# Layer-norm bias carried by shifted rows and weights, a second edge mask buffer, and an own order for the first four graph steps

### What is the reference?

```python
# layer 0: graph attention over all 2048 nodes (every core does all of them)
h = relu(layernorm(x)) ; h = h @ W0
e = leaky_relu(s1[:, None] + s2[None, :], 0.2)
e = where(adj > 0, e, -9e15)
x = x + elu(softmax(e, axis=1) @ h)
# layer 1: 8-head attention, own 256 target rows against all 2048 source rows
h_source = relu(layernorm(x))
hs = layer_norm(h_source, ln1_scale, ln1_bias) ; hs = where(nodemask == 1, hs, 0)
k = hs @ Wk + bk                      # a masked row gives k = bk
v = hs @ Wv + bv
ctx = softmax(where(adj != 0, q @ k.T, NEG)) @ v
# then ctx @ Wo + bo, a residual, a layer norm, gelu(ht @ W1) @ W2, and x + that
```

### What was edited?

- The normalised rows get the node mask added to them (`less_bmean + node` on GpSimd, one more operation per tile): an unmasked row is then z + 1, a masked one 0. The weights become scale * W + lift, with lift = (sum over inputs of (bias - scale) * W) / 256 for each output column. As z sums to 0 over its 256 elements, (z + 1) times these weights is z * scale * W + bias * W.
- So the bias matmuls, `nodes`, `k_bias`, `bias_rows`, `biases` and their two transfers go. bk is a per-partition bias of the ScalarE copy of the keys, now two instructions of 256 columns instead of one of 512. The values are copied plainly, on ScalarE instead of VectorE.
- The lifted weights are made by two VectorE operations of 512 columns, and split in high and low by one operation each on ScalarE and VectorE per half, in steps 2 and 3.
- `edge_mask` has two buffers.
- Steps 0 to 3 of the graph layer are written out on VectorE and ScalarE. From step 4 on, `low_weights(s, 0)` goes ahead of `mask_scores(s + 2)` on VectorE.
- `wq`, `target_rows` and `targetT` have memory of their own in the graph layer, and the query projection writes bank 1 of `pt`; the waits of the first weight copies for it go.

```diff
@@ -308,22 +297,19 @@
             for t in range(X_SLOTS):
                 load_x(t)
             sp.wait_ge(A_proj, PAIRS)
-            sp.dma_start(bkr[:], bk.rearrange("(a d) -> a d", a=1).broadcast_to([P, D])).then_inc(bias_in, 16)
-            sp.dma_start(node_rows_i[0:33, :], nodemask.rearrange("(a n) -> a n", a=1).broadcast_to([33, N])).then_inc(node_rows_in, 16)
             for t in range(3, NT):
                 load_adj(t)
                 if t > X_SLOTS + 1:
                     load_x(t - 2)
                 if t == 6:
-                    sp.wait_ge(bias_made, BIASED)
                     sp.dma_start(wo[:], Wo).then_inc(late_in, 16)
                     sp.dma_start(last_rows[:], late_rows.broadcast_to([P, 4, D])).then_inc(late_in, 16)
             load_adj(NT)
...
-            def biases():
-
-                pool.wait_ge(E_step, POST)
-                pool.wait_ge(W_copied, 1)
-                pool.wait_ge(bias_in, 16)
-                pool.wait_ge(bias_zeroed, 1)
-                pool.tensor_scalar(turned_a[:], bias_rows[:, 0, :], 1.0, None, ALU.mult).then_inc(bias_made, 1)
-                pool.tensor_scalar(bk_a[:], bkr[:], 1.0, None, ALU.mult).then_inc(bias_made, 1)
-                pool.wait_ge(bias_made, 2)
-                pool.tensor_scalar(k_bias[0:1, :], turned_a[0:1, :].bitcast(F32), 1.0, None, ALU.mult).then_inc(bias_made, 1)
-                pool.wait_ge(bias_made, 3)
-                pool.tensor_scalar(k_bias[64:65, :], bk_a[64:65, :].bitcast(F32), 1.0, None, ALU.mult).then_inc(bias_made, 1)
-                pool.wait_ge(bias_made, 4)
-                pool.tensor_tensor(k_bias[32:33, :], bias_rows[32:33, 0, :], turned_a[32:33, :].bitcast(F32), ALU.subtract).then_inc(bias_made, 1)
-                pool.wait_ge(bias_made, 5)
-                pool.tensor_tensor(k_bias[96:97, :], bkr[96:97, :], bk_a[96:97, :].bitcast(F32), ALU.subtract).then_inc(bias_made, 1)
-                pool.wait_ge(bias_made, BIASED)
-
+            def lift():
+
+                pool.wait_ge(key_value_in, 32)
+                pool.tensor_scalar(bq_col, bq_col, -QSCALE, None, ALU.mult).then_inc(bq_scaled, 1)
+                pool.tensor_tensor(lift_col[:], ln1b_col, ln1s_col, ALU.subtract).then_inc(lift_made, 1)
+                pool.wait_ge(lift_made, 1)
+                pool.tensor_scalar(lift_col[:], lift_col[:], 1.0 / D, None, ALU.mult).then_inc(lift_made, 1)
+
+            lift()
             queries()
-            pool.wait_ge(key_value_in, 32)
-            pool.tensor_scalar(bq_col, bq_col, -QSCALE, None, ALU.mult).then_inc(bq_scaled, 1)
             pool.wait_ge(A_turned, PAIRS)
             pool.wait_ge(A_proj, PAIRS)
             pool.tensor_tensor(halves[:], ident[:, 0:2 * HD], ident[:, 2 * HD:4 * HD], ALU.add).then_inc(values_ready, 1)
@@ -395,14 +364,14 @@
             pool.tensor_tensor(quarters[:], halves[:, 0:HD], halves[:, HD:2 * HD], ALU.add).then_inc(values_ready, 1)
 
             for t in range(NT):
-                if t == 1:
-                    biases()
                 pool.wait_ge(E_step, (t + 1) * POST)
                 pool.tensor_tensor(brstd[:, t:t + 1], own_var[:, t:t + 1], minus_half[:, 0:1], ALU.pow).then_inc(E_root, 1)
-                pool.wait_ge(E_root, 3 * t + 1)
+                pool.wait_ge(E_root, 4 * t + 1)
                 pool.tensor_tensor(brstd[:, t:t + 1], brstd[:, t:t + 1], node[:, t:t + 1], ALU.mult).then_inc(E_root, 1)
-                pool.wait_ge(E_root, 3 * t + 2)
+                pool.wait_ge(E_root, 4 * t + 2)
                 pool.tensor_scalar(less_bmean[:, t:t + 1], bmv[:, 1, t, 0:1], brstd[:, t:t + 1], -1.0, ALU.mult, ALU.mult).then_inc(E_root, 1)
...
@@ -476,15 +445,15 @@
                     last = pe.matmul(pa[:, g % 2, k * P:(k + 1) * P], s12[:, t, 1:2].broadcast_to([P, P]), ident[:], start=True, stop=True)
                 last.then_inc(A_spread, 1)
 
-            def turn_biases():
-
-                pe.wait_ge(key_value_in, 32)
+            def spread_lift():
+
+                pe.wait_ge(lift_made, 2)
                 pe.wait_ge(A_hT, PAIRS)
-                for i, w in enumerate((wk, wv)):
+                for i in range(2):
                     for c in range(KC):
-                        last = pe.matmul(pt[:, 0, i * D:(i + 1) * D], ln1b_col[:, c:c + 1].broadcast_to([P, P]), w[:, c, :],
+                        last = pe.matmul(pt[:, 0, i * D:(i + 1) * D], lift_col[:, c:c + 1].broadcast_to([P, P]), key_value[:, i, c, :],
                                          start=(c == 0), stop=(c == KC - 1))
-                last.then_inc(W_turned, 1)
+                last.then_inc(W_spread, 1)
 
             def turn_targets():
...
@@ -551,25 +519,21 @@
                     pe.wait_ge(E_rows_a, p + 1)
                     pe.wait_ge(E_rows_b, p + 1)
                     if p == 0:
-                        pe.wait_ge(W_high, 2 * KC)
-                        pe.wait_ge(W_low, 2 * KC)
-                        pe.wait_ge(nodes_made, 2)
-                        pe.wait_ge(node_ones, 1)
-                        pe.wait_ge(bias_made, BIASED)
-                        pe.wait_ge(Q_copied, 1)
-                    after(pe, E_value, 2 * p)
+                        pe.wait_ge(W_high, KC)
+                        pe.wait_ge(W_low, KC)
+                        pe.wait_ge(Q_whole, KC)
+                    after(pe, E_value, p)
                     for m in range(KC):
                         to, cols = pt[:, 1, m * 2 * P:(m + 1) * 2 * P], slice(m * P, (m + 1) * P)
-                        pe.matmul(to, k_bias[:, cols], nodes[:, p * 2 * P:(p + 1) * 2 * P], start=True, stop=False)
                         products = [(wk_a, rows_a), (wk_b, rows_a), (wk_a, rows_b)]
                         for i, (weight, rows) in enumerate(products):
                             for c in range(KC):
-                                last = pe.matmul(to, weight[:, c, cols], rows[:, c, :], start=False, stop=(i == len(products) - 1 and c == KC - 1))
+                                last = pe.matmul(to, weight[:, c, cols], rows[:, c, :], start=(i == 0 and c == 0), stop=(i == len(products) - 1 and c == KC - 1))
                     last.then_inc(E_k, 1)
 
             def project_values(p):
                 if pair(p):
-                    pe.wait_ge(E_key, p + 1)
+                    pe.wait_ge(E_key, KC * (p + 1))
                     for k in range(2):
                         to, here = pt[:, 1, k * D:(k + 1) * D], slice(k * P, (k + 1) * P)
...
@@ -811,9 +775,8 @@
                     act.activation(hT[:, :, p * 2 * P:(p + 1) * 2 * P], pt[:, p % 2, :].rearrange("p (c n) -> p c n", c=KC), ACT.Relu).then_inc(A_hT, 1)
 
             def high_key_value_weights(c):
-                act.wait_ge(key_value_in, 32)
-                for w, high in ((wk, wk_a), (wv, wv_a)):
-                    act.activation(high[:, c, :], w[:, c, :], ACT.Identity, scale=ln1s_col[:, c:c + 1]).then_inc(W_high, 1)
+                act.wait_ge(W_lifted, c + 1)
+                act.copy(key_value_a[:, :, c, :], key_value[:, :, c, :]).then_inc(W_high, 1)
...
             relu_group(3)
-            high_key_value_weights(0)
             high_pair(5)
             copy_row(1)
-            high_key_value_weights(1)
             high_pair(6)
             high_pair(7)
             copy_row(2)
             copy_row(3)
-            act.wait_ge(W_turned, 1)
-            act.copy(flat(bias_rows[:]), pt[:, 0, :]).then_inc(W_copied, 1)
             act.wait_ge(Q_turned, 1)
             act.copy(flat(targetT[:]), pt[:, 1, :]).then_inc(Q_copied, 1)
 
...
-                        for h in range(PARTS):
-                            act.activation(here[:, h * WIDE:(h + 1) * WIDE], here[:, h * WIDE:(h + 1) * WIDE], ACT.Prelu, **bent_by).then_inc(B_leaky, 1)
-                            exponentiate_part(h)
+
+            def bend_part(h):
+
+                act.wait_ge(B_least, 1)
+                here = edge[:, 0, h * WIDE:(h + 1) * WIDE]
+                act.activation(here, here, ACT.Prelu, bias=s12[:, 0, 0:1], scale=ALPHA, alpha=STEEP).then_inc(B_leaky, 1)
 
             def exponentiate_part(h):
 
@@ -891,25 +850,73 @@
 
             def normalise(t):
                 if tile(t):
-                    act.wait_ge(E_root, 3 * (t + 1))
+                    act.wait_ge(E_root, 4 * (t + 1))
                     act.activation(bent[:, t % 2, :], bent[:, t % 2, :], ACT.Identity, bias=less_bmean[:, t:t + 1], scale=brstd[:, t:t + 1]).then_inc(E_normed, 1)
 
             def high_rows(p):
                 if pair(p):
                     act.wait_ge(E_turned, 2 * p + 2)
-                    if p == 0:
-                        act.wait_ge(Q_proj, 1)
                     after(act, E_v, p)
                     act.copy(flat(rows_a[:]), pt[:, 0, :]).then_inc(E_rows_a, 1)
 
             def copy_keys(p):
                 if pair(p):
                     act.wait_ge(E_k, p + 1)
+                    for m in range(KC):
```

(191 more changed lines are left out.)

33 lines of the change are left out of this document (10 added, 23 removed).

### What did one profiled run look like?

How to read it: one execution, slowest core, us unless ns; L and a number is a source line. 1 busy time by engine, 2 the same in 40 slices (tenths; PEclk the granted TensorE clock), 3 DMA queues, 4 the chain that set the end, 5 groups by cost and what they waited for, 6 DMA issues and landing times.

```text
span 308.3 us, 6526 instructions; the slowest of 8 cores (305.7 to 308.3 us)
## 1 busy us (share of the span) xinstructions
PE 284.7 (92%) x2482; PEld 244.7 (79%) x2482; DVE 247.4 (80%) x538; ACT 210.8 (68%) x345; POOL 82.6 (27%) x104
## 2 busy tenths in 40 slices
PE   7789959977999999999999999998999999989886
PEld 5569848976999999999999999854566657667666
DVE  3686789999889999999999967687888889946442
ACT  2436599868478977789877784214769878599532
POOL 8123400590221122220122211150099900002020
PEclk9979999999899999999999999999999999999999
DMA  6989396109613433234340000000700000000000
GB/s 132 265 252 328 83 271 213 63 7 291 249 32 143 153 136 120 86 121 157 136 146 26 2 0 2 1 2 0 274 0 3 3 2 0 2 2 3 1 2 34
DMA packets 7979, 28.88 MB, mean 94 GB/s; under 512 B 1131, under 2 KB 3819, under 8 KB 5355
## 3 DMA queue, kind: packets, MB, share of 16 engines
q1 hardware_dynamic: 7948, 28.47, 28.9%
HBM read 28.20 MB, written 0.26 MB: 92 GB/s over the span
## 4 chain that ended last, share of the span: by engine, by line
PE 71%; DVE 11%; ACT 6%; issue 6%; DMA 3%; POOL 1%; SPq 1%; DVEq 0%; ACTq 0%; POOLq 0%
PE pa L531 25%; PE pt L444 9%; PE pq L444 8%; PE pq L620 6%; PE pa L635 5%; PE pq L467 4%; PE pt L567 4%; PE pt L578 3%; DMA x_in_rows<-in_x 3%; DVE ring L1142 2%; PE pa L749 2%; PE pq L729 2%; ACT edge L865 2%; DVE edge L1045 1%; PE pa L601 1%
## 5 line engine op out<-in xcount | busy, mean ns | idle before, releaser
L531 PE MATMUL pa<-proj_a,weight_a 128*128 128x256 f32 x256 | 75.4, 295 | 6.1 <-issue 3.4
L531 PE MATMUL pa<-proj_a,weight_b 128*128 128x256 f32 x256 | 72.9, 285 | 0.0
L531 PE MATMUL pa<-proj_b,weight_a 128*128 128x256 f32 x256 | 72.8, 284 | 0.0
L531 PEld LDWEIGHTS pa<-proj_a,weight_a 128*128 128x128 f32 x256 | 49.3, 192 | 8.8 <-issue 6.4
L531 PEld LDWEIGHTS pa<-proj_b,weight_a 128*128 128x128 f32 x256 | 49.5, 193 | 0.0
L531 PEld LDWEIGHTS pa<-proj_a,weight_b 128*128 128x128 f32 x256 | 49.4, 193 | 0.0
L856 ACT CAST weight_a<-pq 128x1024 fp32r<-128x1024 f32 x32 | 32.5, 1016 | 16.8 <-PE pq L444 16.8
L936 ACT ACTIVATE ring<-ring,least 128x1024 f32<-128x1024 f32 x32 | 36.9, 1154 | 8.9 <-DVE least L1142 8.9
L401 POOL TENSOR_TENSOR brstd<-own_var,minus_half 128x1 f32<-128x1 f32 x16 | 8.9, 554 | 127.2 <-DVE own_var L1085 127.2
L1054 DVE TENSOR_TENSOR weight_b<-pq,weight_a 128x1024 fp32r<-128x1024 f32 x32 | 39.1, 1221 | 2.6 <-ACT weight_a L856 2.6
L1142 DVE CUSTOM_DVE_ANT_0 ring<-pq,mask,least 128x512 f32<-128x512 f32 x48 | 34.0, 746 | 4.6 <-PE pq L620 4.6
(11 more groups left out here) (167 smaller groups left out, 543.2 us busy)
## 6 DMA issues: line engine op xcount, KB each, us to landing
adj_in<-in_adj SPq DMA_DIRECT2D x18, 1024.0 KB, 5.2
x_tile<-in_x SPq DMA_DIRECT2D x16, 128.0 KB, 2.6
w<-in_W SPq DMA_DIRECT2D x2, 1024.0 KB, 7.9
x_in_rows<-in_x SPq DMA_DIRECT2D x3, 512.0 KB, 10.2
x_in_rows<-in_x SPq DMA_DIRECT2D x2, 256.0 KB, 3.4
key_value<-in_Wkv SPq DMA_DIRECT2D x1, 512.0 KB, 11.1
last_rows<-in_late_rows SPq DMA_DIRECT2D x1, 512.0 KB, 5.5
node_rows_i<-in_nodemask SPq DMA_DIRECT2D x1, 264.0 KB
```

The lines of the kernel that those rows point to most:

```text
L531: last = pe.matmul(pa[:, t % 2, 0:D], weights[:, h, k * P:(k + 1) * P], rows[:, j, :], start=(j == 0 and i == 0), stop=(j == NT - 1 and i ...
```

### How fast was the old version?

| what | us |
|---|---|
| time before, median of 3 executions | 310.21 (310.15 to 310.67) |
| the profiled execution's own time | 310.1 |
| its span on the slowest core (core 6) | 308.3 |
| spans of the eight cores | 305.7 to 308.3 |
| TensorE busy, of the span | 284.7 (92%) |
| VectorE busy | 247.4 (80%) |
| ScalarE busy | 210.8 (68%) |
| GpSimd busy | 82.6 (27%) |

### What was predicted before the run?

VectorE was taken to bound the graph layer's start and TensorE the part from about 80 us; gains of 2.2 (start), 1.9 and 1.0 (steady steps) and 0.2 us (end) made 5.3 us less: 304.9 us, range 302.6 to 307.8.

### What happened to the run time?

New time over old: 0.9872, so faster.

The changed kernel takes 306.24 us (median of 4 executions, 305.77 to 306.67) against 310.18 us for the kernel before beside it. The ratio is 0.9872, with a 95% interval of 0.9851 to 0.9893, so it is faster by 3.9 us.

The account below looks back on a forecast made before the run.

Parts of the forecast that it names:

- the start: Start of the graph layer, where VectorE sets the pace: 2.2 us less, of the 7.8 us that TensorE idles.
- the steady steps: Graph layer from about 80 us, TensorE the limit: 1.9 us less from bias matmuls, 1.0 us from VectorE's lighter work.
- the handover: End of the graph layer: value addition of 0.47 us leaves VectorE's chain, GpSimd adds about 0.3 us; 0.2 us less.
- The bounds: Whole kernel: 302.6 us if the clock dip also goes, 307.8 us if the start gives nothing, 311.5 us for the slower case.
- 1 us for the second mask buffer: Start of the graph layer: VectorE builds masks in idle time ahead of the first scores, about 1 us gained.
- VectorE's new operations: Start of the graph layer: two lifts and two plain splits of 512 columns, estimated at 0.65 us each.
- the sixteen bias matmuls: Steady steps: each holds TensorE 0.12 us, on the chain, so removing them saves 1.9 us.
- VectorE's shorter list: Steady steps: two value additions a pair fewer and earlier splits take most of TensorE's 0.26 us idle in 20; 1.0 us.
- GpSimd's fourth operation: End of the graph layer: puts about 0.3 us, sized by the third operation, before the last rows.
- the clock: Start of the graph layer: the dip to 0.91 might go (302.6 us), or a denser start might bring a longer dip.
- The strongest rival: Each step: ScalarE's key and value copies stop TensorE 0.6 us a pair, start's gain lost; near 311.5 us; slower had chance 0.05.

### Why was the prediction right, and where a step of it was off?

The time fell inside the range, 306.2 us against 304.9 forecast, with the sum too large by 1.4 us. The main cause of the gain is the new order of VectorE and ScalarE with the second mask buffer. Put alone into the kernel before, it took 306.0 us, ratio 0.984 (0.981 to 0.987), and the whole change has a ratio of 0.987 (0.985 to 0.989); the folded biases without that order and buffer took 326.5 us. That the total came so near is in part luck: the start was forecast 2.3 us too small, the steady steps 0.8 us too large, and the handover with the wrong sign. The bounds do not follow from the terms either: without the start's 2.2 us the sum is 307.1 us and not 307.8 us, and with ScalarE stopping TensorE for 0.6 us in each of eight pairs it is 311.9 us and not 311.5 us.

- Start of the graph layer. The prediction said that VectorE sets the pace there, and that 2.2 us are gained. The direction was right and the term too small: from the first masked scores to the first value projection the mean core went from 52.2 to 47.6 us. The order with the second mask buffer alone brings 3.0 us of it, and the folding alone, in the old order and without the fourth GpSimd operation, 2.7 us; together they bring 4.5 us. The prediction's 1 us for the second mask buffer was not measured by itself. VectorE's new operations were sized at 0.65 us each; they took 0.74 and 0.68 us.
- Steady steps. The prediction gave 1.9 us to the sixteen bias matmuls and 1.0 us to VectorE's shorter list. The steps gained 2.1 us, and the order alone, with every bias matmul still in place, gained the same 2.1 us. This step failed in its reason: with the order alone, a pair of steps loses the wait of 0.26 us and the 0.20 us by which the products behind it were slower. Removing 0.12 us from TensorE's list, twice a pair, brought nothing more once the order was new, as TensorE then waits 0.06 us, it seems for VectorE, and the products behind the wait take 0.19 us longer. Removed work on the busiest engine counted here only as far as the next engine's chain allowed, and VectorE was busy 19.07 us of 20 before.
- Handover to the attention. The prediction said 0.2 us less, by moving the last value addition from VectorE to ScalarE. It missed in sign: the stretch from the last value projection to the last attention score went from 54.6 to 55.9 us in the mean. ScalarE's list has the value copy ahead of the attention's first exponential, whose input was ready earlier, so TensorE stands still for 1.8 us instead of 1.1 us. On five of eight cores TensorE's clock then falls to 1.2 GHz for a few us, and eight transposes take 1.86 or 1.90 us instead of 1.09 us. With the exponential put ahead of the copy, the kernel took 303.1 us, no core had the dip, and the stretch took 54.0 us.
- GpSimd's fourth operation. The prediction sized it at 0.3 us, ahead of the last rows. There it took 0.20 us. What it did not see is that the operation is cheap only by the new order: in the old order it is held behind VectorE's addition of scores for 2.24 us a tile, and the kernel takes 326.5 us; without the operation the same kernel takes 306.7 us.
- From the mean to the slowest core. The terms were added as if every core gained the same. The mean core gained 5.6 us, near the forecast of 5.3; the slowest, by whose time the kernel is judged, gained 3.8 us. Of its lag of 3.3 us behind the mean, 3.0 us lie in the first stage, where its clock was 0.83 in the first 20 us, and 0.8 us at the handover, where it had the dip, less 0.4 us that it was ahead of the mean in between. Over four executions each, the slowest core's span lay 3.2 us above the mean of the eight in the changed kernel and 2.1 us above it with the exponential put ahead of the copy. The prediction had the clock only as a source of a longer or shorter start.
- The strongest rival was that ScalarE's added copies of keys and values, ahead of each step's high copy, stop TensorE for 0.6 us a pair. In the steady steps TensorE idled 0.05 us in 20, so they did not. It was the right kind of cause in the wrong place: the last value copy cost 1.1 us per core at the one place where TensorE had no work queued behind it.

### What carries over to other kernels?

When work moves from one engine to another, look at the place in the receiving engine's list, at the ends of a loop above all: a copy of 0.59 us ahead of an exponential that was ready kept TensorE idle for 1.1 us more on every core and brought clock dips on some, and with one swap the kernel took 3.2 us less. Read what a small GpSimd operation will run beside: 128 elements took 0.19 us beside one VectorE instruction and 2.24 us beside another. Before counting the removal of work on the busiest engine, ask how much slack the engine behind it has, and test each half of a change alone, as both halves here claim the same microseconds.

### What was not expected of the hardware?

The same GpSimd operation on 128 elements takes 0.19 us while VectorE reads one operand from PSUM, and 2.24 us while VectorE adds two SBUF tensors for 2.29 us; the operation before it, beside VectorE's mask operation, took 1.33 us. In the kernel of 326.5 us, with folded biases in the old order, this came to 30.2 us of waiting of ScalarE in 14 waits on the slowest core. TensorE's clock fell at the handover on five cores of eight after 1.8 us without work in the changed kernel, and on three of sixteen in two other kernels with the same gap. It fell on none after 1.1 us or 0.75 us, and on none where the 1.8 us were filled with products that nobody reads.
